# Gaussians and W1 as two fp32r parts stacked on 128 rows, in a graph network of 64 graphs

### Which function is being tuned?

```python
h = relu(layernorm(x))
# layer 0, e = A = adj
g = exp(coeff * (e[..., None] - offsets) ** 2)        # 64 Gaussians per edge
f = softplus(g @ W1.T + b1) - ln2                     # 64 -> 128
Wf = (f @ W2.T + b2) * A * A
y = einsum('bjf,bijf->bif', h @ Wa.T, Wf)
x = x + (softplus(y @ Wd1.T + bd1) - ln2) @ Wd2.T + bd2
# layer 1
h = relu(layernorm(x))
for _ in range(2):
    h = swish((adj @ h) @ W + b)
out = x + h
```

### What does the change do?

The Gaussians of one graph (gau) are split by GpSimd in a part rounded to fp32r and a remainder, also fp32r, in an order of the edges tile by tile. SyncE copies both parts, SBUF to SBUF, into gstack: the first part on partitions 0 to 63, the remainder on 64 to 127, for either half of the edges. W1hl holds W1 in the same way as fp32r part and remainder, each already twice over 128 rows. The product is now W1hl[0] and then W1hl[1] against the stacked parts, on all 128 rows, added up in psX. There are four visits per pair instead of three: 3 and 2 tiles for each graph. The transpose of the edge values, its copy by ScalarE and erow are gone: eT is stored from its 128 partitions, in pieces of 5 values (20 bytes). Several operations stand at other places in the orders of the engines, rfb and adjQ have three buffers, the products that only keep TensorE busy are partly left out or moved, and the loop runs two more steps.

```diff
-        e_dram = nc.dram_tensor("edge_values", (NB, TILES, P), F32).ap()
+        e_dram = nc.dram_tensor("edge_values", (NB, 2, P, TILES // 2), F32).ap()
...
-        rfb = [sb(f"rfb{k}", [P, 2, P]) for k in range(2)]
-        adjQ = [sb(f"adjQ{k}", [P, 2, P]) for k in range(2)]
+        rfb = [sb(f"rfb{k}", [P, 2, P]) for k in range(3)]
+        adjQ = [sb(f"adjQ{k}", [P, 2, P]) for k in range(3)]
...
-        erow = [sb(f"erow{k}", [TILES, P]) for k in range(2)]
         eb = [sb(f"eb{k}", [P, HALF]) for k in range(2)]
         dsq = sb("dsq", [P, HALF])
-        gau = sb("gau", [P, 2, HALF])
+        gau = sb("gau", [P, HALF])
+        gau_hi = sb("gau_hi", [P, HALF], F32R)
+        gau_lo = sb("gau_lo", [P, HALF], F32R)
+        gstack = sb("gstack", [P, 2, 2, HALF], F32R)
+        W1hl = sb("W1hl", [P, 2, P], F32R)
...
-        psE = psX[0:TILES, 1, 0:P]
-        psO = psX[:, 1, P:P + 4]
+        psO = psX[:, 1, 0:4]
...
-        VISITS = [(0, 4), (4, 7), (7, 10)]
+        VISITS = [(0, 3), (3, 5), (5, 8), (8, 10)]
...
+            def stack(f, part, src, ready):
+
+                sp.wait_ge(S[ready], f.n + 1)
+                wait(sp, S["x_d"], 8 * f.pair - (0 if f.p2 else 4))
+                for s in range(2):
+                    sp.dma_start(gstack[part * NG:(part + 1) * NG, s, f.p2, :].bitcast(F32),
+                                 src[s * NG:(s + 1) * NG, :].bitcast(F32)).then_inc(S[f"gs_in{f.p2}"], 16)
...
-                    sp.wait_ge(S["erow_d"], m.n + 1)
-                    sp.dma_start(e_dram[bass.ds(m.n, 1)].rearrange("b t p -> (b t) p"), erow[m.p2][:, :])\
-                      .then_inc(S["e_out"], 16)
+                    sp.wait_ge(S["w_d"], TILES * (m.n + 1))
+                    sp.dma_start(e_dram[bass.ds(m.n, 1)].rearrange("b s p i -> (b p) s i"),
+                                 eT[m.p4][:, :].rearrange("p (s i) -> p s i", s=2)).then_inc(S["e_out"], 16)
+                f = b + -2
+                if f.within(NB):
+                    stack(f, 0, gau_hi, "ghi_d")
+                if m.within(NB):
                     sp.wait_ge(S["e_out"], 16 * m.n + 16)
                     wait(sp, S["dsq_d"], m.n - 1)
                     for s in range(2):
-                        src = e_dram[bass.ds(m.n, 1), s * TILES // 2:(s + 1) * TILES // 2]
-                        sp.dma_start(eb[m.p2][s * NG:(s + 1) * NG, :],
-                                     src.rearrange("b t p -> b (t p)").to_broadcast((NG, HALF)))\
+                        src = e_dram[bass.ds(m.n, 1), s].rearrange("b p i -> b (p i)")
+                        sp.dma_start(eb[m.p2][s * NG:(s + 1) * NG, :], src.to_broadcast((NG, HALF)))\
                           .then_inc(S[f"eb_in{m.p2}"], 16)
-                o = b + -(Z2_STEP + 1)
-                if b.p2 == 1 and o.within(NB):
+                if f.within(NB):
+                    stack(f, 1, gau_lo, "glo_d")
...
-            def first_product(b, c, k):
+            def first_product(c, k, offs):
 
                 start, stop = VISITS[k]
-                pe.wait_ge(S["gau_d"], 2 * c + (2 if k else 1))
-                if k < 2:
-
-                    pe.wait_ge(S["erow_d"], min(b.n, NB))
-                    pe.wait_ge(S["oo_d"], min(b.pair + 1 + b.p2, NB // 2))
-                wait(pe, S["ex_d"], 3 * c + k)
-                flat = gau[:, :, :].rearrange("p g n -> p (g n)")
-                for s in range(2):
-                    last = mm(psX[:, s, 0:(stop - start) * P], W1T[s * NG:(s + 1) * NG, :],
-                              flat[s * NG:(s + 1) * NG, start * P:stop * P])
-                    last.then_inc(S["x_d"], 1)
+                if c == 0:
+                    pe.wait_ge(S["w1hl_d"], 1)
+                pe.wait_ge(S[f"gs_in{k // 2}"], 64 * c + 64)
+                pe.wait_ge(S["oo_d"], min(offs, NB // 2))
+                wait(pe, S["ex_d"], 4 * c + k)
+                for w in range(2):
+                    for s in range(2):
+                        flat = gstack[:, s, :, :].rearrange("p g n -> p (g n)")
+                        last = mm(psX[:, s, 0:(stop - start) * P], W1hl[:, w, :],
+                                  flat[:, start * P:stop * P], w == 0, w == 1)
+                        if w == 1:
+                            last.then_inc(S["x_d"], 1)
...
-            def edge_rows(b, m):
-                pe.wait_ge(S["w_d"], TILES * m.n + TILES)
-                wait(pe, S["oo_d"], min(prep_pair(b).pair, NB // 2))
-                wait(pe, S["erow_d"], m.n)
-                psX_free(b)
-                nc.tensor.transpose(psE, eT[m.p4][:, :], ident).then_inc(S["et_d"], 1)
-
-            def offsets(b, q):
+            def visits(b, k):
+                return min(4 * b.pair + k + 1, 4 * NB // 2)
+
+            def offsets(q, done):
                 wait(pe, S["oo_d"], q.pair)
                 pe.wait_ge(S["deg_d"], q.pair + 1)
-                if (b + -2).within(NB):
-                    pe.wait_ge(S["erow_d"], b.n - 1)
-                psX_free(b)
+                wait(pe, S["ex_d"], done)
...
 
             def even_step(b):
                 q, m = prep_pair(b), b + -1
-                s_e, s_2 = b + -E_STEP, b + -Z2_STEP
+                s_d, s_e, s_1, s_2 = b + -(D_STEP + 1), b + -E_STEP, b + -(Z1_STEP + 1), b + -Z2_STEP
                 expands(b, 0)
                 filter_pair(b, 0)
                 if s_e.within(NB):
                     into_features(s_e)
-                if m.within(NB):
-                    edge_rows(b, m)
                 scatter_pair(b, 0)
                 expands(b, 2)
                 filter_pair(b, 2)
@@ -508,64 +513,64 @@
                     layer(s_2, 2)
                 scatter_pair(b, 2)
                 expands(b, 4)
-                if (b + -2).within(NB):
-                    first_product(b, (b + -2).pair, 0)
                 filter_pair(b, 4)
                 if q.within(NB):
                     adjacency(q)
                 scatter_pair(b, 4)
+                expands(b, 6)
+                filter_pair(b, 6)
                 if q.within(NB):
                     ranks(q)
-                expands(b, 6)
-                filter_pair(b, 6)
+                if (b + -2).within(NB):
+                    first_product((b + -2).pair, 0, b.pair + 1)
                 scatter_pair(b, 6)
                 expands(b, 8)
                 filter_pair(b, 8)
                 if s_e.within(NB):
                     neighbours(s_e, 1)
                 scatter_pair(b, 8)
+                if (b + -2).within(NB):
+                    first_product((b + -2).pair, 1, b.pair + 1)
 
             def odd_step(b):
                 f, q, m = rf_pair(b), prep_pair(b), b + -1
-                s_d, s_1 = b + -D_STEP, b + -Z1_STEP
+                s_d, s_e, s_1, s_2 = b + -D_STEP, b + -(E_STEP + 1), b + -Z1_STEP, b + -(Z2_STEP + 1)
                 expands(b, 0)
                 filter_pair(b, 0)
                 if s_1.within(NB):
                     layer(s_1, 1)
                 scatter_pair(b, 0)
+                if q.within(NB):
+                    offsets(q, visits(b + -3, 1))
                 expands(b, 2)
                 filter_pair(b, 2)
-                if q.within(NB):
-                    offsets(b, q)
-                if m.within(NB):
-                    edge_rows(b, m)
                 if f.within(NB):
                     transposed(f)
                 scatter_pair(b, 2)
                 expands(b, 4)
-                if (b + -2).within(NB):
-                    first_product(b, (b + -2).pair, 1)
                 filter_pair(b, 4)
                 if s_d.within(NB):
                     into_hidden(s_d)
                 scatter_pair(b, 4)
                 expands(b, 6)
                 filter_pair(b, 6)
+                if (b + -3).within(NB):
+                    first_product((b + -3).pair, 2, b.pair + 2)
                 if f.within(NB):
                     features(f)
                 scatter_pair(b, 6)
                 expands(b, 8)
-                if (b + -2).within(NB):
-                    first_product(b, (b + -2).pair, 2)
                 filter_pair(b, 8)
+                if (b + -3).within(NB):
+                    first_product((b + -3).pair, 3, b.pair + 2)
+                scatter_pair(b, 8)
                 if s_1.within(NB):
                     neighbours(s_1, 2)
-                scatter_pair(b, 8)
...
-                if t in (0, 6, 8):
-
-                    wait(dve, S["y_mm"], TILES * (b.n - 4) + (t + 2 if t else 6))
+                if t % 2 == 0:
+
+                    wait(dve, S["y_mm"], TILES * (b.n - 4) + t + 2)
                 if t == 0:
-                    wait(dve, S["et_d"], b.n - 3)
+                    wait(dve, S["e_out"], 16 * (b.n - 3))
...
-                    wait(act, S["msg_d"], TILES * (b.n - 4) + 6)
-                if t == 7:
-                    wait(act, S["msg_d"], TILES * (b.n - 3))
+                wait(act, S["msg_d"], TILES * (b.n - 4) + t + 1)
```

(206 more changed lines are left out.)

38 lines of the change are left out of this document (16 added, 22 removed).

### Where does the old version spend its time?

How to read it: one execution, slowest core, us unless ns; L and a number is a source line. 1 busy time by engine, 2 the same in 40 slices (tenths; PEclk the granted TensorE clock), 3 DMA queues, 4 the chain that set the end, 5 groups by cost and what they waited for, 6 DMA issues and landing times.

```text
span 781.6 us, 21140 instructions
## 1 busy us (share of the span) xinstructions
PE 759.8 (97%) x5844; PEld 668.7 (86%) x5844; DVE 645.1 (83%) x2863; ACT 645.8 (83%) x1283; POOL 350.9 (45%) x611
## 2 busy tenths in 40 slices
PE   7899999999999999999999999999999999999993
PEld 6778898988889898888989888898988889898883
DVE  5678889888888888888888888889888888888752
ACT  3667898889889888988988898898889889888853
POOL 5724355544445554444555444455544445531111
PEclk9999999999999999999999999999999999999997
DMA  3111112111211211121121122112112211110200
GB/s 112 56 56 55 36 59 63 50 39 62 63 45 58 62 45 44 62 64 44 56 63 51 39 62 63 43 58 63 50 39 62 63 45 50 49 48 27 56 8 15
DMA packets 47027, 40.70 MB, mean 52 GB/s; under 512 B 4800, under 2 KB 38208, under 8 KB 46912
## 3 DMA queue, kind: packets, MB, share of 16 engines
q1 hardware_dynamic: 46912, 39.35, 16.9%
HBM read 34.81 MB, written 4.52 MB: 50 GB/s over the span
## 4 chain that ended last, share of the span: by engine, by line
PE 89%; issue 5%; POOL 2%; ACT 1%; DVE 1%; DMA 1%; SPq 0%; POOLq 0%; ACTq 0%; DVEq 0%
PE psT L333 43%; PE psY L333 19%; PE psM L333 13%; PE psX L333 11%; PE psX L401 1%; PE psM L418 1%; PE psM L429 1%; DMA eb<-edge_values 0%; ACT KG L952 0%; DMA cst<-in_packed 0%; POOL xb L1186 0%; POOL h L1124 0%; DVE Wsc L641 0%; POOL rs L1109 0%; DVE msg L649 0%
## 5 line engine op out<-in xcount | busy, mean ns | idle before, releaser
L333 PE MATMUL psT<-parts,Q 128*128 128x384 f32 (+1 forms) x1280 | 265.8, 329 | 2.4 <-DVE Wsc L641 1.1
L641 DVE SCALAR_TENSOR_TENSOR Wsc<-KG,cst,psT 128x128 f32<-128x128 f32 x640 | 196.0, 344 | 43.8 <-ACT KG L952 42.3
L952 ACT ACTIVATE KG<-psT 128x512 f32<-128x512 f32 x320 | 188.7, 590 | 39.8 <-PE psT L333 39.7
L333 PEld LDWEIGHTS psT<-wT,hid 128*128 128x128 f32 x1280 | 168.8, 190 | 59.8 <-issue 59.3
L333 PE MATMUL psT<-wT,hid 128*128 128x128 f32 x1280 | 204.2, 282 | 1.1 <-ACT hid L906 0.8
L333 PE MATMUL psY<-Wsc,msg 128*128 128x128 f32 x1280 | 195.0, 275 | 0.0
L333 PEld LDWEIGHTS psT<-parts,Q 128*128 128x128 f32 x1280 | 190.2, 190 | 5.4 <-issue 3.1
L649 DVE SCALAR_TENSOR_TENSOR msg<-psT,eT,KG 128x128 f32<-128x128 f32 x640 | 194.1, 345 | 0.6 <-PE psT L333 0.2
L333 PEld LDWEIGHTS psY<-Wsc,msg 128*128 128x128 f32 x1280 | 168.4, 192 | 0.7
L1105 POOL TENSOR_SCALAR tt<-mv 128x2 f32<-128x2 f32 x32 | 7.5, 233 | 290.0 <-DVE mv L631 290.0
L901 ACT ACTIVATE ex<-psX,cst 128x768 f32<-128x768 f32 (+1 forms) x96 | 92.2, 961 | 12.6 <-PE psX L333 12.6
(11 more groups left out here) (102 smaller groups left out, 1191.8 us busy)
## 6 DMA issues: line engine op xcount, KB each, us to landing
eb<-edge_values SPq DMA_DIRECT2D x128, 160.0 KB, 3.1
adjin<-in_adj SPq DMA_DIRECT2D x32, 128.0 KB, 3.0
xin<-in_x SPq DMA_DIRECT2D x32, 128.0 KB, 2.9
xpost<-in_x SPq DMA_DIRECT2D x32, 128.0 KB, 2.9
out<-res SPq DMA_DIRECT2D x32, 128.0 KB, 2.8
edge_values<-erow SPq DMA_DIRECT2D x64, 5.0 KB
iota<-in_slots SPq DMA_DIRECT2D x1, 320.0 KB, 5.9
cst<-in_packed SPq DMA_DIRECT2D x1, 320.0 KB, 6.2
```

The costliest lines, as they stand in the source:

```text
L333: return nc.tensor.matmul(o, a, b, start=start, stop=stop)
L641: v.scalar_tensor_tensor(Wsc[b.p4][:, t * P:(t + 1) * P], KG[b.p4][:, t, 0, :], tcol[:, t:t + 1], psT[:, bank(b, t), 1, :], ALU.is_equal, ...
L952: a(KG[b.p4][:, t - 1:t + 1, :, :], psT[:, k:k + 2, 0:3:2, :], ACT.Copy).then_inc(S["gc_d"], 1)
```

### How fast was the old version?

| | |
|---|---|
| median of 3 runs | 784.62 us (783.62 to 787.26) |
| profiled execution | 783.41 us, span 781.6 us, mean granted TensorE clock 0.994 |
| TensorE busy | 759.8 us (97%), weight loads 668.7 us |
| VectorE, ScalarE busy | 645.1 us, 645.8 us (83% each) |
| GpSimd busy | 350.9 us (45%) |
| DMA | 40.70 MB in 47,027 packets, 16.9% of 16 engines |
| chain that ended last | TensorE 89%: psT 43%, psY 19%, psM 13%, psX 11% and 1% (transposes of eT) |

### Did it help?

The kernel now needs 24.8% more time.

The kernel after the change takes 978.55 us (median of 4 runs, 976.46 to 985.65) against 784.39 us for the kernel before: 1.248 times as long, with a 95% interval of 1.241 to 1.256. The profiled execution took 985.65 us, its span is 983.6 us. That is 194 us slower, where 28 us faster was forecast.

What follows compares the result with a forecast made beforehand. TensorE was taken to set the pace, at 22.8 us per pair. A net saving of 0.85 to 1.23 us per pair, 27 to 39 us over 32 pairs, with some 5 us taken back by waits, led to 756 us, range 738 to 778.

Steps and rivals of the forecast that it cites:

- What TensorE would save: W1 visits and transposes on TensorE: 3.33 and 0.22 us leave, 2.32 plus up to 0.4 come; net 0.85 to 1.23 us per pair.
- What leaves TensorE shortens the period: Steady loop: work taken off TensorE shortens the 22.8 us period per pair, until VectorE comes close at 19.9 us.
- GpSimd work of 2.8 us per graph fits: Added GpSimd work, estimated at 2.8 us per graph, fits beside its 12.01 us busy in 25.
- A short wait in some steps, 5 us: TensorE's visit that needs the second stacked half: a short wait in some steps takes back some 5 us.
- The chain from the last edge list to the second stacked half: Edge list to stacked copy: 0.3 + 1.8 + 1.1 + 1.1 + 2.6 = 6.9 us, the visit roughly 6.7 us after the list.
- The other side: Slower, chance 0.10: 20-byte store and doubled traffic land 1 us late every step, TensorE waits for stacked Gaussians, about 795 us.

### Why was the prediction wrong?

**The main cause.** At 58 of 64 three-tile visits, the first of each graph, TensorE waits for the copies that stack the remainder of the Gaussians. With visits on a constant tile, which wait for no copy, the kernel took 811 us instead of 979 us: 167 of the 194 us of loss hang on that wait. What makes the copies so late is a loop through four engines' fixed orders: visit, ScalarE's Gaussians, GpSimd's split, SyncE's issues, copy, visit. Two things in that loop were measured. The wide split on GpSimd holds up VectorE's operations that work from SBUF to SBUF, and behind them come the edge sums and statistics that SyncE's store and GpSimd wait for; with splits of about the same length but 16 columns wide the kernel took 879 us, 100 us less. And SyncE's queue carries this chain and that of the edge values one behind the other; without the split's length or width the kernel still took 863 us, and without the wait as well 801 us. These amounts belong to that order of taking things away: without the wait the wide split cost only 10 us, since it hardly fell beside VectorE's Q.

**What TensorE would save: all but right.** The prediction put the four new visits at 2.32 us plus up to 0.4 us per pair, against 3.33 us for the old three and 0.22 us for the transposes. In the kernel after, a visit of three tiles delays the next product by 428.53 - 427.71 = 0.82 us and one of two tiles by 430.94 - 430.38 = 0.56 us, so 2.76 us per pair. That leaves 0.79 us saved, 25 us over 32 pairs, just under the forecast 27 to 39 us:

```profile
427.71 0.98 PE L350 MATMUL psX<-gstack,W1hl 128*128 128x384 f32 x4 [2.71 <-DMA gstack<-gau_lo]
428.53 0.61 PE L350 MATMUL psM<-wT,h1T 128*128 128x128 f32 x4
...
430.38 0.72 PE L350 MATMUL psX<-gstack,W1hl 128*128 128x256 f32 x4
430.94 0.61 PE L350 MATMUL psY<-Wsc,msg 128*128 128x128 f32 x4
```

**"What leaves TensorE shortens the period": wrong, even without the stack.** With the wait, the split's width and the copies all gone, the kernel took 794 us and the steady period was 22.9 us (mean of 20 pairs), 22.8 us before, though about 0.8 us of TensorE's work per pair is gone. The saving turned into small waits:

```profile
300.00:500.00 200.00, 196.67 (x1523) 190.49 (x1522) 172.22 (x779) 179.50 (x350) 105.64 (x203) 1.00 0.19 52
...
L348 PE MATMUL psX<-gfix,W1hl 128*128 128x256 f32 x256 | 46.0, 302 | 23.2 <-ACT ex L900 20.0
```

These are the window from 300 to 500 us of that run, where the kernel before has TensorE busy for 200.00 us, ScalarE for 175.19 us and VectorE for 175.34 us, and the group of two-tile visits (gfix is the constant tile that the visits read there). ScalarE has one more visit per pair to serve, is busy 179.50 us of 200, and frees psX late: TensorE waits 20 us for `ex`. In the window the idle time is only 3.3 us, 0.4 us per pair, and TensorE's busy time per pair fell from 22.8 to 22.5 us and not by 0.8 us. A part of the wait does not count as idle, since products overlap:

```profile
414.70 0.89 ACT L900 ACTIVATE ex<-psX,cst 128x768 f32<-128x768 f32 x1
415.02 0.61 PE L348 MATMUL psT<-wT,hid 128*128 128x128 f32 x4
415.74 0.71 PE L348 MATMUL psX<-gfix,W1hl 128*128 128x256 f32 x4
```

This two-tile visit starts 0.11 us after the products before it have ended and 0.15 us after `ex`, while the three-tile visit at 412.76 us, which waits for nothing, starts 0.25 us before the end of the products ahead of it. How much of the 0.8 us goes this way was not added up. The first five pairs ended 4 us later (109.4 against 105.5 us), the end after the last pair's offsets took 2 us longer (85.7 against 83.4 us). Whether the new orders, the 20-byte store or the fourth visit makes these waits was not tried apart.

**"GpSimd work of 2.8 us per graph fits": wrong.** The prediction counted GpSimd's busy time only, at an estimate for which it gave no row. The split took 1.46 + 1.94 = 3.4 us. It did fit in GpSimd's time (57% busy), but while it runs, VectorE's tensor-scalar operations from SBUF to SBUF are held up: Q, the ownership matrix that the expand products need, rose from 0.95 to 1.39 us on average with 2.47 us where they met, the write of `parts` from 0.29 to 0.65 us, Qdist from 0.56 to 0.77 us. Operations that read PSUM did not change: the message operation took 345 ns before and after. This term, left out of the sum, was worth 100 us: so much less did the kernel take with splits of nearly the same length on 16 columns.

The Trainium skill, "SBUF — State Buffer", section "SBUF: two separate sides", says that GpSimd shares one pair of SBUF ports with those VectorE operations that run in a two-port mode (or, beside a GpSimd operation that reads SBUF, have two SBUF inputs), and that this pair is an exclusive lock, which the one that starts first holds for its whole instruction while the other is blocked. This case's trace agrees in the main: Q began 0.12 us after the beginning of the subtraction on GpSimd and ended 0.7 us after its end, 2.47 us in all. Alone it takes 0.94 us, more than these 0.7 us, so that it stood for the whole subtraction is not shown.

**"A short wait in some steps, 5 us": the step that failed.** The chain from the last edge list to the second stacked half was put at 6.9 us, to a visit 6.7 us away, and the wait at 5 us in all. TensorE waited for the remainder 58 times, 107 us in all, and without this wait the kernel took 167 us less. Take one pair in the middle of the kernel after. In its even step the chain was nearly right: the store of the edge values is issued at 407.02 us and the visit runs at 414.25 us, 7.2 us, of which TensorE waited 0.6 us. In its odd step 9.0 us pass from the store at 418.71 us to the visit at 427.71 us, and TensorE waited 2.7 us. Over pairs 4 to 28 the mean is 8.2 us in even and 8.7 us in odd steps, so both steps missed; of the 114 us that TensorE stood idle ahead of W1 visits, 41 us lie in even steps and 73 us in odd ones. The odd step was taken to be like the even one and is not: its split begins 3.1 us after its Gaussians on average, 0.07 us in the even step. In that pair it begins at 419.1 us, because GpSimd has thirteen operations ahead of it, which waited for VectorE's statistics behind the Q that the split before had held up; and that split had come only after a hidden operation of ScalarE that waits for the previous visit. So the first part's copies go out 1.8 us after the store, and the last copies land 4.1 us after their issue began, where the sum had 2.6 us, a term without a row (the median of the remainder's copies is 3.6 us). A chain of 6.9 us for a gap of 6.7 us is also no basis for a small wait: the visit's delay comes back through ScalarE and GpSimd as a later split. One exchange in ScalarE's order, the exponential ahead of that hidden operation, gave 923 us, 56 us less.

**The other side was named with too small a size.** The prediction's strongest rival was late copies, 1 us in every step, at 795 us. By its own terms this is 64 us more for 64 steps and some 33 us saved, so about 815 us. The mechanism was the one that came, but as a loop: a pair takes 28.1 to 29.3 us instead of 22.8 us, 2.7 to 3.3 us more per step. The period of 28.1 us is that between the two visits at 399.65 and 427.71 us; 29.3 us is the mean of 20 pairs. (29.3 - 22.8) x 26 pairs makes 169 us of the 202 us between the two profiled spans, the start and the end the rest.

### What carries over to other kernels?

When a saving on the busiest engine is bought with a copy that this engine waits for, write down the whole loop from one use to the next through every engine's fixed order, in each kind of step, before subtracting the saving: a chain as long as the time it has is a forecast of a wait that can feed itself. Wide GpSimd operations in a kernel whose VectorE works SBUF to SBUF are to be charged to VectorE too, at the spot where they meet. And with two dependent chains in one in-order DMA-issuing queue, ask what the second one waits for: with splits of 16 columns, moving the copies ahead of the edge store took away TensorE's wait of 85 us for them, made ScalarE wait 98 us for the edge values and TensorE 99 us for ScalarE, and the time rose from 863 to 906 us.

### What did the runs show of the hardware?

Two rows of the same window, 20 to 40 us, of the kernel before and of the kernel after show the granted clock (last but two):

```profile
20.00:40.00 20.00, 17.88 (x164) 14.91 (x165) 12.94 (x64) 13.42 (x26) 14.51 (x21) 1.00 0.18 54
```

```profile
20.00:40.00 20.00, 13.69 (x57) 11.43 (x57) 11.36 (x52) 10.70 (x20) 15.83 (x22) 0.76 0.36 86
```

In the kernel before TensorE had its upper level (2.4 GHz) for this whole window; in the kernel after it had the lower one (1.2 GHz) for a part of it. One such fall came after a stretch in which TensorE waited and was busy for 1.34 of 2.50 us:

```profile
27.50:30.00 2.50, 1.34 (x7) 1.08 (x8) 1.28 (x8) 1.79 (x5) 2.05 (x2) 1.00 0.00 0
30.00:32.50 2.50, 2.50 (x11) 2.17 (x10) 1.17 (x9) 1.19 (x2) 1.20 (x1) 0.52 0.60 133
```

Over the whole run the mean is 0.946 against 0.994; by the two levels I estimate 2 x (1 - 0.946) x 983.6 = 106 us at the lower one. There the expand products lasted up to 689 ns; 445 ns was the most in the kernel before. TensorE's busy time rose from 759.8 to 780.6 us, though it had less to do; it was 748.8 us where the wait, the wide split and the copies were gone and the mean clock was 0.986. So it seems that the waits cost a second time, as products at the lower clock; no run took this apart.

Small GpSimd operations did not hold VectorE up here: beside a power of a 128x2 tile and a copy of 16 columns, Q took 0.94 us. The reverse was seen: that power took 1.56 us beside VectorE's `parts` and Q operations, and the same form of operation 0.72 us elsewhere.
